# Attention: the norm's statistics put into the banks of the score waves, four waves an image moved, V items spread

**Profile.** The page is one execution under the profiler, slowest core; times in us unless marked ns, Lnnn a source line. Parts: engine busy times, 40 slices in busy tenths (PEclk is TensorE's granted clock), DMA queues, the critical chain, the costliest instruction groups (busy, mean ns, idle before and its releaser), DMA issues. The chain is left out here.

```text
span 2721.6 us, 82721 instructions
## 1 busy us (share of the span) xinstructions
PE 2518.8 (93%) x35488; PEld 1309.0 (48%) x35488; DVE 1859.5 (68%) x2359; ACT 1544.4 (57%) x2626; POOL 1491.7 (55%) x1153
## 2 busy tenths in 40 slices
PE   4898779999999999999999999988599999999999
PEld 3555344555555545545555555544244444444444
DVE  5898569898898988888988988883333333333332
ACT  2445137676676676676767777675344444445443
POOL 3566347877887887788788777877101101011110
PEclk9889889999999999999999999999699999999999
DMA  3223132113113121131131121100301010010100
GB/s 119 78 107 139 51 102 63 41 34 103 34 34 103 33 88 51 37 109 37 36 103 37 44 80 34 51 32 2 117 24 47 24 37 32 23 46 23 46 23 24
DMA packets 67535, 152.95 MB, mean 56 GB/s; under 512 B 13314, under 2 KB 17343, under 8 KB 67199
## 3 DMA queue, kind: packets, MB, share of 16 engines
q1 hardware_dynamic: 67198, 148.05, 17.1%
HBM read 59.17 MB, written 37.75 MB: 36 GB/s over the span
## 5 line engine op out<-in xcount | busy, mean ns | idle before, releaser
L1317 DVE TENSOR_REDUCE b_mxp<-b_mx 128x4 f32<-128x2048 f32 x384 | 877.0, 2284 | 138.3 <-PE b_mx L1164 135.4
L1451 ACT ACTIVATE s_stage<-b_st 128x512 f32<-128x512 f32 x864 | 490.8, 598 | 296.3 <-PE b_st L1148 281.2
L1561 POOL TENSOR_TENSOR b_pair<-s_stage 128x512 f32<-128x512 f32 x384 | 502.6, 1330 | 215.2 <-ACT s_stage L1451 214.6
L1148 PE MATMUL b_st<-b_qst,b_kst 97*32 97x256 f16 (+2 forms) x10944 | 559.5, 277 | 31.2 <-issue 9.0
L1814 DVE TENSOR_TENSOR c_gs<-c_g,c_gs 128x512 f16<-128x512 f32 x192 | 132.8, 691 | 482.7 <-ACT c_gs L1887 482.7
L1451 ACT ACTIVATE b_ex<-b_st 128x512 f32<-128x512 f32 x672 | 388.7, 598 | 86.4 <-PE b_st L1148 64.4
L1735 PE MATMUL c_hid<-c_z,c_wi 128*128 128x512 f16 x1728 | 406.6, 381 | 11.5 <-DVE c_z L1807 11.5
L1148 PEld LDWEIGHTS b_st<-b_qst,b_kst 97*32 97x32 f16 (+2 forms) x10944 | 247.5, 96 | 340.1 <-ACT s_stage L1451 121.2
L1750 PE MATMUL c_acc<-c_gs,c_wo 128*128 128x512 f16 x1728 | 404.0, 379 | 0.0
L1561 POOL TENSOR_TENSOR b_pair<-b_ex 128x512 f32<-128x512 f32 x288 | 360.1, 1280 | 0.1
L1883 ACT ACTIVATE c_g<-c_hid,c_bias 128x512 f32<-128x512 f32 x192 | 131.4, 684 | 363.7 <-PE c_hid L1735 363.5
(11 more groups left out here) (184 smaller groups left out, 3206.6 us busy)
## 6 DMA issues: line engine op xcount, KB each, us to landing
s_first_x<-after_conv SPq DMA_DIRECT2D x9, 1536.0 KB, 7.7
b_qst<-b_staged0q SPq DMA_DIRECT2D x192, 64.0 KB, 2.0
b_kst<-b_staged0k SPq DMA_DIRECT2D x192, 64.0 KB, 2.0
b_v<-b_vstaged SPq DMA_DIRECT2D x24, 512.0 KB, 3.3
after_attention<-s_first_x SPq DMA_DIRECT2D x8, 1536.0 KB, 5.9
c_x<-after_attention SPq DMA_DIRECT2D x16, 768.0 KB, 5.3
out<-c_ob SPq DMA_DIRECT2D x16, 768.0 KB, 6.7
s_next_x<-after_conv SPq DMA_DIRECT2D x7, 1536.0 KB, 9.9
```

What stands on the lines that cost most here:

```text
L1148: last = nc.tensor.matmul(st[n % NST][c:c + tile, j * QUERIES:(j + 1) * QUERIES], kst[g][0:depth, s, kt * P + c:kt * P + c + tile], qst[g] ...
L1317: nc.vector.reduce_max(mxp[x % 2][:, w // 2, :, w % 2], mx[:, :, :], AX_X).then_inc(mx_taken, 1)
L1451: nc.scalar.activation(ex[u % 2][e][s][:, :], st[n % NST][:, :], ACT.Exp, scale=SCALE).then_inc(exp_ready, 1)
L1561: nc.gpsimd.tensor_tensor(pair[u % 2][s][:, :], ex[u % 2][0][s][:, :], ex[u % 2][1][s][:, :], ALU.add).then_inc(pair_ready, 1)
```

**Old kernel.**

| what | before |
|---|---|
| time, median of 3 (lowest, highest) | 2723.07 us (2720.8, 2723.33) |
| profiled execution, its own time | 2723.35 us |
| its span in the trace | 2721.6 us |
| TensorE busy over the span | 2518.8 us (93%) |
| VectorE busy | 1859.5 us (68%) |
| ScalarE busy | 1544.4 us (57%) |
| GpSimd busy | 1491.7 us (55%) |
| mean granted clock of TensorE | 0.974 |
| maxima of the waves, VectorE, 384 of 2284 ns | 877.0 us |
| idle of VectorE before them | 138.3 us |
| matmuls of the waves, TensorE | 152.6 us busy, 35.2 us idle before them |

**Reference program.**

```python
t = _to_tokens(x)                                # 8 x 1024 tokens x 384
t = t + _L1_attn_ref(_ln_t(t), Wq, Wk, Wv, Wo, bo)
...
def _ln_t(v, eps=1e-05):
    m = jnp.mean(v, axis=-1, keepdims=True)
    s = jnp.var(v, axis=-1, keepdims=True)
    return (v - m) / jnp.sqrt(s + eps)
...
# 12 heads of 32: scores, softmax over 1024 keys, values, output projection
scores = jnp.einsum('bhqd,bhkd->bhqk', q, k) * SCALE
probs = jax.nn.softmax(scores, axis=-1)
out = jnp.einsum('bhqk,bhkd->bhqd', probs, v)
```

**Patch.**

`stat_bank` names a bank of `mx` for the mean and the variance of h in place of `pj`. The mean matmuls stand at the end of the halves (10, 0) and (12, 1), the variances at the end of (16, 0) and (17, 0), each in place of that half's wave. The wave itself is written into the middle of the next half, behind its third score tile, and waits until VectorE has read the statistic. VectorE reads the statistic ahead of that wave's maximum. With `pj` free of statistics, the V items of u 10, 11, 16 and 17 and the item of u 13 are worked in pieces over both halves.

```diff
         def stat_bank(m, h):
-            return st[h] if isinstance(m, int) and m == 1 else pj
+            return st[h][:, :] if isinstance(m, int) and m == 1 else mx[:, h, :]
...
-        VAR_AT = V_UNITS[2:4]
-        MEAN_AT = ((V_UNITS[0], 1), (V_UNITS[1] + 2, 0))
-        WHOLE = {V_UNITS[0]: 0, V_UNITS[1]: 1, V_UNITS[1] + 2: 1, VAR_AT[0]: 0, VAR_AT[1]: 0}
-        CENTRE_FROM = (5, 1)
+        MEAN_AT = ((V_UNITS[0], 0), (V_UNITS[1] + 1, 1))
+        VAR_AT = ((V_UNITS[2], 0), (V_UNITS[3], 0))
+
+        def stats_in(u, e, load):
+            return load and (u, e) in MEAN_AT + VAR_AT
+
+        def stats_ahead(u, e, load):
+            return stats_in(*((u, 0) if e else (u - 1, 1)), load)
...
# TensorE, unit
-                whole = 1 if u == KC else WHOLE.get(u)
+                whole = 1 if u == KC else None
+
+                def stats(e):
+                    pe.wait_ge(mx_taken, WAVES * b + 2 * u + e + AHEAD)
+                    if (u, e) in MEAN_AT:
+                        mean(b + 2, MEAN_AT.index((u, e)))
+                    else:
+                        var(b + 2, VAR_AT.index((u, e)))
+
+                def wave_behind_stats(e):
+                    at = (u, 0) if e else (u - 1, 1)
+                    if at in MEAN_AT:
+                        pe.wait_ge(centred, KC * (2 * (b + 2) + MEAN_AT.index(at) + 1))
+                    else:
+                        pe.wait_ge(inv_ready, NORMED * (2 * (b + 2) + VAR_AT.index(at)) + 1)
+                    wave(b, 2 * u + e - 1)
...
-                    if load and (u, e) in MEAN_AT:
-                        mean(b + 2, MEAN_AT.index((u, e)))
...
-                    if load and u in VAR_AT and e == 1:
-                        var(b + 2, VAR_AT.index(u))
                     scores(b, u, e, 2, tile)
+                    if stats_ahead(u, e, load):
+                        wave_behind_stats(e)
...
-                    if has_wave(b, 2 * u + e):
+                    if stats_in(u, e, load):
+                        stats(e)
+                    elif has_wave(b, 2 * u + e):
                         wave(b, 2 * u + e)
...
# VectorE, unit
-                    for h in range(HALVES):
-                        k = n - CENTRE_FROM[h]
-                        if load and u == MEAN_AT[h][0] and 0 <= k < KC:
-                            centre(b + 2, h, k)
-                    if load and (u, n) in ((VAR_AT[0], 5), (VAR_AT[1], 5)):
-                        invert_std(b + 2, 0, 2 * (u - VAR_AT[0]))
+                    if load and (u, n) == (VAR_AT[1][0], 1):
+                        invert_std(b + 2, 0, 2)
...
-                    if load and (u, n) in ((VAR_AT[1], 7), (VAR_AT[1] + 1, 5)):
-                        invert_std(b + 2, 1, 2 * (u - VAR_AT[1]))
+                    if load and (u, n) == (VAR_AT[1][0] + 1, 5):
+                        invert_std(b + 2, 1, 2)
...
+                def take_stats(e):
+                    at = (u, 0) if e else (u - 1, 1)
+                    if at in MEAN_AT:
+                        for k in range(KC):
+                            centre(b + 2, MEAN_AT.index(at), k)
+                    else:
+                        invert_std(b + 2, VAR_AT.index(at), 0)
+
                 for n in range(8):
-                    if n % 4 == 0 and has_wave(b, 2 * u + n // 4 - 1):
+                    late = stats_ahead(u, n // 4, load)
+                    if n % 4 == 0 and late:
+                        take_stats(n // 4)
+                    if n % 4 == (2 if late else 0) and has_wave(b, 2 * u + n // 4 - 1):
                         take_wave(b, 2 * u + n // 4 - 1)
                     beside(n)
...
# ScalarE, unit
-                    if qkv and u >= FIRST and n == {None: 6, 0: 3, 1: 7}[WHOLE.get(u)]:
+                    if qkv and u >= FIRST and n == 6:
                         stage_high(b + 1, u - FIRST)
...
# GpSimd, unit
-                    if load and s == 0 and u - 1 in VAR_AT:
-                        invert(b + 2, VAR_AT.index(u - 1))
+                    if load and s == 2 and u in (VAR_AT[0][0], VAR_AT[1][0]):
+                        invert(b + 2, u - VAR_AT[0][0])
```

More of the change, by code:

```diff
@@ L1070, in mean @@
             def mean(m, h):
-                take(stat_bank(m, h), centred, KC * (2 * m + h + 1))
+                if m == 1:
+                    take(st[h], centred, KC * (2 * m + h + 1))
                 pe.wait_ge(x_folded, 4 * m + 2 * h + 2)
-                nc.tensor.matmul(stat_bank(m, h)[:, :], mean_w[:, :], xs[h][:, :], start=True, stop=True
+                nc.tensor.matmul(stat_bank(m, h), mean_w[:, :], xs[h][:, :], start=True, stop=True
                                  ).then_inc(mean_ready, 1)
             def var(m, h):
-                take(stat_bank(m, h), inv_ready, NORMED * (2 * m + h) + 1)
+                if m == 1:
+                    take(st[h], inv_ready, NORMED * (2 * m + h) + 1)
                 pe.wait_ge(sq_folded, 4 * m + 2 * h + 2)
-                nc.tensor.matmul(stat_bank(m, h)[:, :], mean_w[:, :], xs[h][:, :], start=True, stop=True
+                nc.tensor.matmul(stat_bank(m, h), mean_w[:, :], xs[h][:, :], start=True, stop=True
                                  ).then_inc(var_ready, 1)
@@ L1273, in centre @@
                 dve.wait_ge(mean_ready, 2 * m + h + 1)
-                nc.vector.tensor_tensor(xl[:, k, at], xl[:, k, at], stat_bank(m, h)[:, :],
+                nc.vector.tensor_tensor(xl[:, k, at], xl[:, k, at], stat_bank(m, h),
                                         ALU.subtract).then_inc(centred, 1)
@@ L1281, in invert_std @@
                     dve.wait_ge(sq_folded, 4 * m + 4)
-                    nc.vector.transpose(std_turned[:, :], stat_bank(m, h)[:, :]).then_inc(inv_ready, 1)
+                    nc.vector.transpose(std_turned[:, :], stat_bank(m, h)).then_inc(inv_ready, 1)
                     dve.wait_ge(inv_ready, at + 1)
```

**After the run.** New time over old: 1.0113, so slower.

| | before | after |
|---|---|---|
| time, median of 4 | 2722.24 us (2720.8 to 2723.33) | 2753.99 us (2750.92 to 2756.77) |
| span in the trace | 2721.6 us | 2755.0 us |
| TensorE busy | 2518.8 us | 2528.7 us |
| VectorE busy | 1859.5 us | 1875.0 us |
| mean granted clock of TensorE | 0.974 | 0.974 |

The changed kernel takes 1.0113 times the time of before, 95% interval 1.0101 to 1.0125: 31.8 us slower.

The account below looks back on a forecast made before the run. TensorE was taken to bound the kernel where the change acts. Terms of 0.8 + 1.0 + 0.5 - 1.3 = +1.0 us an image, times six images, gave +6 us: 2729 us, range 2711 to 2740.

Parts of the forecast that it names:

- TensorE bounds the stage; idle that can be won back is scarce.: Attention stage where the change acts: TensorE sets the time, busy 189.34 of 195.7 us an image, so little idle is recoverable.
- 1.3 us an image won from the wait in the light half of unit 11: Light half of a unit whose V item stood whole in the other: TensorE's 1.01 us wait goes, 1.3 us an image won.
- A switch of tile form for each spread V item, 0.2 us of idle, four times.: Four V items spread over two halves: each leaves the 128-wide form once more, 4 x 0.2 = 0.8 us an image added.
- A late wave behind a mean waits 0.5 us, twice.: Moved wave after each mean: centring and hand-overs, about 2.1 us, against some 1.5 us of TensorE work; 0.5 us, twice an image.
- Behind a variance the late wave waits for nothing.: Moved wave after each variance: the 0.72 us before the statistic's bank is read is hidden, so nothing is added.
- The next wave is 2.8 us behind the late one.: Wave after each late one: needs its maximum, about 2.8 us against 2.5; 0.2 to 0.3 us, four times, counted 0.5 an image.
- Nothing happens in units 18 and 19.: Units 18 and 19, behind the variances: the forecast's sum held no term for them.
- An alternative it named: evened halves end waits further on, and the kernel comes out faster, at 2710 us.: Late waves cost nothing, evened halves end later waits: 2.2 us an image less, 13 us, 2710 us; chance of faster 0.30.

**Why the prediction was wrong.**

The forecast was 2729 us, in a range of 2711 to 2740: +1.0 us in each of the six images that carry the change. Measured were 2754.0 us, 31.8 us over the kernel before, +4.9 us an image. An image of the attention stage is 24 units.

**The main cause.** The change made TensorE wait for VectorE at places where VectorE is held up by GpSimd. Four shift instructions of VectorE (8 x 32 elements, SBUF to SBUF) take 0.77 us alone, and 2.65 us where three full-width additions of GpSimd run; behind the first mean TensorE's late wave then waits 1.71 us. In unit 18 they rose from 0.78 to 2.1 us, because the change had moved GpSimd's small power away from under them, and in four of six images the product behind them rose from 0.42 to 1.53 us, so that the next wave waited 1.66 us. With GpSimd held back in unit 10 and the power put back, and everything else of the change kept, the kernel took 2735.9 us against 2754.0, and the excess over the kernel before fell from 31.8 to 11.6 us. By unit that is 1.58 + 1.39 = 2.97 us an image, 17.8 us in six. Alone, GpSimd held back gave 8 us and the power put back 10.

The Trainium skill, page "SBUF — State Buffer", section "Who interferes with whom", says that a tensor_scalar of VectorE in a two-port mode, and any instruction of VectorE with two SBUF inputs while GpSimd reads SBUF, needs a port pair that GpSimd uses too, and that the one that issues second blocks until the first is through. Beside GpSimd's additions the traces agree: the product, with two SBUF inputs, took 1.53 us when an addition began 0.03 us ahead; when the product was first, by 0.003 us, it took 0.42 us and the addition 1.57 in place of 1.28; and the centring, which reads one input from PSUM, took 0.68 us for each tile beside additions as without them. In which mode the shifts ran no trace shows, but with the first mean a half unit later they took 1.03, 1.20, 1.27 and 1.21 us, and each ended 0.03 to 0.04 us behind an addition, 4.80 us in all. Beside GpSimd's power the traces differ from the rule, and the measurement decides: the product took 0.43 us in the middle of a power that reads SBUF and lasted 2.91 us.

**The rest, about 11.6 us, is the net price of the moved waves and the spread V items**: 1.93 us an image that stayed when both meetings were removed (unit 10 and 11 together +0.45, 13 +0.76, 16 +0.72, 17 +0.31, 18 and 19 -0.31). The trace of that kernel splits it. The late waves wait 0.59 and 0.46 us behind the means, and the waves behind the four late ones 0.14, 0.34, 0.14 and 0.14; the wait of 1.05 us in unit 11 is gone; and TensorE is busy longer in the four V units, by 0.43, 0.22, 0.43 and 0.17 us. Only for unit 11 was spreading tested alone (0.23 us); the late waves were not tried without the spread items.

Step by step:

- *TensorE bounds the stage; idle that can be won back is scarce.* Right. The largest gain of a unit was 0.81 us.
- *1.3 us an image won from the wait in the light half of unit 11, the half without the V item.* The wait that went was 1.05 us and the unit gained 0.81, but the reason was wrong. With that unit's V item whole again, and the norm's work out of the half before it, the wave waited 0.11 us and the unit took 7.71 us, less than spread (7.94). The wait had come with the first mean and its centring, behind which VectorE's maximum was late, not from the uneven halves.
- *A switch of tile form for each spread V item, 0.2 us of idle, four times.* In unit 11 the size came out, 0.23 us, by luck: the 0.21 us was read in a row of weight loads, and the row of matmuls that starts with it shows no idle. What spreading costs is busy time: in unit 16 the V item's matmuls take 2.45 us in four pieces where they took 2.00 in two. Over the four V units TensorE is busy 1.25 us longer where the sum had 0.8.
- *A late wave behind a mean waits 0.5 us, twice.* Right for the second mean (0.46 us) and wrong for the first (1.71 us). This is the step that failed: it took VectorE to be free when the mean is ready. The first mean stands at the end of the half in which VectorE makes the shifts, and the trace of before already had them at 2.46 us there. With GpSimd held back the wait was 0.59 us, near the estimate. In two of six images the long wait was followed by a lower granted clock (0.57 over 4 us in one of them), 1.4 us more each.
- *Behind a variance the late wave waits for nothing.* Right: its 0.72 us are hidden, and the wait is 0.00 at both.
- *The next wave is 2.8 us behind the late one.* Right: 2.80 us wherever the clock did not fall. Counted at 0.5 us an image for all four; the four waits sum to 0.76.
- *Nothing happens in units 18 and 19.* The second term that failed, as it was put at nothing without a reason. The power's move cost 1.39 us an image there, the difference between the changed kernel and the one with the power put back. The move stood in the diff, as a small line of GpSimd.
- *An alternative it named: evened halves end waits further on, and the kernel comes out faster, at 2710 us.* Units 18 and 19 fell from 15.88 to 15.80 us in two images of the changed kernel, and to 15.57 us in all six with the power put back. No unit behind those gained.

The estimate was +1.0 us an image; 1.93 us remained for its terms, and 2.97 us came from VectorE's meetings with GpSimd, which it didn't have: 4.9.

**What to carry to other kernels.**

Before a wait is moved to a new place, read what its releaser does there, instruction by instruction: an engine's delay that was harmless before is paid for once the bounding engine waits behind it (here shifts of 2.46 us cost no wait, and shifts of 2.65 us one of 1.71). Where VectorE and GpSimd both work in SBUF, moving a small instruction of the one changes what the other meets; look at the mean duration of the same instructions, place by place, before and after. And judge an experiment by the stretch that it edits as well as by the total: here one total moved by 5 us, the way that was forecast, for reasons that lay in other units, while the edited unit moved the other way.

**What the runs showed of the hardware.**

- Four VectorE instructions of 8 x 32 elements took 0.77, 1.5, 2.1, 2.65 or 4.80 us, by the run of GpSimd additions (1.28 us each, back to back) that they met; in the run of 4.80 us each of the four ended with one addition. Beside GpSimd's power on 128 x 16 elements (2.92 us) they took 0.77 us, and a product with two SBUF inputs 0.43.
- Which of the two began first, by 0.003 to 0.03 us, decided between 0.42 and 1.53 us for one VectorE product, and between 15.80 and 17.55 us for two units. The same code was in the long form in four, five or all six images of a run.
- A wait of TensorE of 1.71 us was followed by a fall of the granted clock (0.57 over 4 us in one image) in two of six images, and by none in the other four; a wait of 0.59 us at the same place was followed by none in twelve images. Single falls stood elsewhere in the attention stage too, one of them in the kernel before (0.72 over 1020 to 1026 us).
